# A WKV-and-mixture-of-experts kernel on one core: the last turn in one pass, the last tile's norm first in each queue at the half boundary, four zero products fewer, two routing buffers in PSUM

**Profile.** One profiled execution on the slowest core, in us unless ns is written; L12 is line 12 of the kernel. 1 busy time (PEld: TensorE's weight loads), 2 busy tenths in 40 slices (PEclk: granted clock), 3 DMA queues, 4 the chain that ended last, 5 costly groups with the idle time before them and its releaser, 6 DMA issues.

```text
span 274.6 us, 5114 instructions
## 1 busy us (share of the span) xinstructions
PE 248.9 (91%) x1555; PEld 215.7 (79%) x1555; DVE 142.3 (52%) x373; ACT 139.3 (51%) x275; POOL 164.4 (60%) x158
## 2 busy tenths in 40 slices
PE   6585799799999999999999869899999999998994
PEld 1333689698788787878888869898888888897994
DVE  4688855773627863595439633532423333323352
ACT  2874547435576536844694257236344353445331
POOL 5146542239685758576858484238795866789331
PEclk9759779999999999999999965999999999999998
DMA  6842450000505141423224052300415050700011
GB/s 186 254 138 63 131 165 27 2 0 5 141 31 135 59 130 43 113 81 99 73 51 123 21 155 57 115 2 0 122 53 145 30 157 16 223 27 1 2 38 38
DMA packets 43366, 22.34 MB, mean 81 GB/s; under 512 B 34128, under 2 KB 43344, under 8 KB 43344
## 3 DMA queue, kind: packets, MB, share of 16 engines
q1 hardware_dynamic: 42496, 21.63, 27.3%
q10 hardware_dynamic: 848, 0.43, 0.5%
HBM read 21.01 MB, written 1.05 MB: 80 GB/s over the span
## 4 chain that ended last, share of the span: by engine, by line
PE 51%; DVE 15%; issue 14%; POOL 10%; ACT 8%; DMA 1%; DVEq 1%; POOLq 0%; ACTq 0%
PE bank L712 27%; PE bank L733 17%; POOL wlo L373 5%; DVE t_sb L1074 3%; POOL t_lo L402 3%; DVE t_sb L1080 2%; DVE inv L948 2%; ACT normed L477 2%; POOL rstd L381 2%; PE bank L670 2%; ACT t_hi L571 1%; DVE bank L937 1%; PE bank L629 1%; PE bank L719 1%; PE bank L748 1%
## 5 line engine op out<-in xcount | busy, mean ns | idle before, releaser
L402 POOL TENSOR_TENSOR t_lo<-t_sb,t_hi 128x256 fp32r<-128x256 f32 (+1 forms) x65 | 64.5, 992 | 81.5 <-ACT t_hi L571 74.0
L373 POOL TENSOR_TENSOR wlo<-raw,whi 128x768 fp32r<-128x768 f32 x48 | 88.3, 1841 | 15.9 <-ACT whi L536 15.8
L712 PE MATMUL bank<-h_hi,whi 128*128 128x256 f32 (+1 forms) x264 | 95.1, 360 | 2.9 <-POOL wlo L373 1.7
L712 PE MATMUL bank<-h_lo,whi 128*128 128x256 f32 (+1 forms) x264 | 90.2, 341 | 0.0
L712 PE MATMUL bank<-h_hi,wlo 128*128 128x256 f32 (+1 forms) x264 | 89.6, 340 | 0.0
L1074 DVE TENSOR_TENSOR t_sb<-bank,s_sb 128x256 f32<-128x256 f32 (+1 forms) x66 | 35.9, 544 | 94.9 <-PE bank L719 46.9
L571 ACT ACTIVATE t_hi<-t_sb 128x256 fp32r<-128x256 f32 (+1 forms) x66 | 33.9, 513 | 99.1 <-DVE t_sb L1080 99.1
L712 PEld LDWEIGHTS bank<-h_hi,whi 128*128 128x128 f32 x264 | 52.6, 199 | 8.0 <-issue 2.7
L712 PEld LDWEIGHTS bank<-h_hi,wlo 128*128 128x128 f32 x264 | 52.2, 198 | 5.3
L712 PEld LDWEIGHTS bank<-h_lo,whi 128*128 128x128 f32 x264 | 52.3, 198 | 3.9
L733 PE MATMUL bank<-whi,t_hi 128*128 128x256 f32 x192 | 51.2, 295 | 0.3 <-ACT t_hi L571 0.3
(11 more groups left out here) (115 smaller groups left out, 196.9 us busy)
## 6 DMA issues: line engine op xcount, KB each, us to landing
raw<-in_L_ffn_w_gate_dram SPq DMA_DIRECT2D x16, 384.0 KB
raw<-in_L_ffn_w_up_dram SPq DMA_DIRECT2D x16, 384.0 KB
raw<-in_L_ffn_w_down_dram SPq DMA_DIRECT2D x48, 128.0 KB
out_dram<-x SPq DMA_DIRECT2D x4, 256.0 KB, 2.4
x_sb<-in_x_dram SPq DMA_DIRECT2D x1, 512.0 KB, 7.7
ctx_tile<-in_ctx_dram SPq DMA_DIRECT2D x4, 128.0 KB, 5.2
x_sb<-in_x_dram SPq DMA_DIRECT2D x1, 256.0 KB, 3.6
ctx_sb<-in_ctx_dram SPq DMA_DIRECT2D x1, 256.0 KB, 6.0
```

The costliest lines, as they stand in the source:

```text
L373: pool.tensor_tensor(split_view(wlo, slot, part), raw_parts(slot, part), split_view(whi, slot, part).bitcast(F32), ALU.subtract).then_inc( ...
L402: pool.tensor_tensor(t_lo[k % 2][:, c], t_sb[:, c], t_hi[k % 2][:, c].bitcast(F32), ALU.subtract).then_inc(t_lo_ready, 1)
L712: last = nc.tensor.matmul(ps[:, c], up_weight(w, slot, part, k, j), h[:, k, tokens], start=(i == 0), stop=(i == len(terms) - 1))
```

**Old kernel.**

| | us |
|---|---|
| median of 3 runs | 275.34 |
| lowest, highest | 273.87, 275.37 |
| the profiled execution, own time | 276.37 |
| span of its profile | 274.6 |
| PE busy in the span | 248.9 (91%) |
| PE weight loads busy | 215.7 (79%) |
| DVE busy | 142.3 (52%) |
| ACT busy | 139.3 (51%) |
| POOL busy | 164.4 (60%) |

**Reference program.**

```python
def _wkv(w, u, k, v):
    def step(carry, kv_t):
        p, q, o = carry
        kt, vt = kv_t
        no = jnp.maximum(o, u + kt)
        A = jnp.exp(o - no)
        E = jnp.exp(u + kt - no)
        y = (A * p + E * vt) / (A * q + E)
        no2 = jnp.maximum(w + o, kt)
        A2 = jnp.exp(w + o - no2)
        E2 = jnp.exp(kt - no2)
        return ((A2 * p + E2 * vt, A2 * q + E2, no2), y)
    ...

def _L0_ffn_ref(hidden_states, gate_w, w_gate, w_up, w_down):
    ...
    probs = jax.nn.softmax(x @ gate_w, axis=-1)
    w, sel = jax.lax.top_k(probs, K)
    w = w / jnp.sum(w, axis=-1, keepdims=True)
    ...
    g = jnp.einsum('ech,ehi->eci', xg, w_gate)
    u = jnp.einsum('ech,ehi->eci', xg, w_up)
    y = jnp.einsum('eci,eih->ech', jax.nn.silu(g) * u, w_down).reshape(E * C, H)
    out = jnp.zeros((T + 1, H), x.dtype).at[t_slot].add(w_slot[:, None] * y)
    return out[:T].reshape(B, S, H)

x = x + _L0_xattn_ref(16, 64, 256, w, u, _layernorm(x, axis=-1), ctx_2048)
x = x + _L0_ffn_ref(_layernorm(x, axis=-1), gate_w, w_gate, w_up, w_down)
```

**Patch.** Four things change. (1) The last turn of the second half runs over all 512 columns at once instead of in two passes: the outputs of the half's first pair of tiles are then added at the very end, too, and the last split of `t_lo` on DVE is over 512 columns. (2) At the half boundary the last tile's residual and its norm statistics stand before the first half's output on DVE, its reciprocal root stands before the first step's `t_lo` on POOL, and its norm stands one step earlier on ACT. (3) The matmuls by zero between the transposes of the first two units and that of the first unit's mixed values go from 7 to 3. (4) The routing buffers `replaced` (all tiles) and `rest` (the first two units) move from SBUF to PSUM, and on POOL two splits of the second group's weights (`wlo`) move behind the second unit's reciprocal root.

```diff
--- before.py
+++ after.py
@@ -145,8 +145,6 @@
         inv = sets("inv", lambda n: [P, n * PAIRS, S])
         mixed = sets("mixed", lambda n: [P, KT * n * P])
 
-        replaced = sets("replaced", lambda n: [P, n, E])
-        first_rest = [sb(f"first_rest{i}", [P, NT, E]) for i in range(2)]
         rank = sb("rank", [P, 1, E])
         top, neg_max = sets("top", lambda n: [P, n, TOP]), sets("neg_max", lambda n: [P, n])
         top_sum = sets("top_sum", lambda n: [P, 2, n])
@@ -197,7 +195,10 @@
         num_ps = [pairs(ps, n) for ps, n in zip(v_ps, (NT, NT, 1))]
 
         wts = [ps.rearrange("p (n e) -> p n e", e=E) for ps in logits_ps]
-        rest = [*first_rest, bank[7][:, 448:448 + E].rearrange("p (n e) -> p n e", e=E)]
+        rest = [ps.rearrange("p (n e) -> p n e", e=E) for ps in
+                (bank[4][:, 128:128 + NT * E], bank[1][:, 128:128 + NT * E], bank[7][:, 448:448 + E])]
+        replaced = [ps.rearrange("p (n e) -> p n e", e=E) for ps in
+                    (bank[4][:, 64:64 + NT * E], bank[1][:, 64:64 + NT * E], bank[7][:, 480:480 + E])]
 
 
         def y_tile(t):
@@ -244,11 +245,10 @@
...
         PASSES = (0, 1)
         WHOLE = (None,)
         HALF_STEPS = GROUPS * GT + TURN_STEPS
-        ALL_STEPS = 2 * HALF_STEPS + TURN_STEPS
+        ALL_STEPS = 2 * HALF_STEPS
         HALF_SPREADS = GROUPS + 2
 
         def steps_before(half, it):
@@ -391,8 +391,7 @@
                 split_low(0, part, 0)
             power(first, first.second_norm)
             split_low(0, 2, 0)
-            for part in range(3):
-                split_low(1, part, 1)
+            split_low(1, 0, 1)
 
             def product_low(n, k, p):
 
@@ -404,7 +403,7 @@
             def turn(half, it, passes, beside={}, split=(1, 2), leave_last=False):
                 for p in passes:
                     for k in range(TURN_STEPS):
-                        if not (leave_last and p == 1 and k == TURN_STEPS - 1):
+                        if not (leave_last and k == TURN_STEPS - 1):
                             product_low(steps_before(half, it) + (p or 0) * TURN_STEPS + k, k, p)
                         for stage in beside.get((p or 0, k), []):
                             stage()
@@ -419,15 +418,18 @@
 
             third, last = later(2), later(LATER[-1])
             power(second, second.second_norm)
+            for part in range(1, 3):
+                split_low(1, part, 1)
             turn(0, 0, PASSES, {(0, 0): [lambda: power(third, third.first_norm)]}, split=(2,))
             with pool.Fori(0, TURNS - 1) as again:
                 chain.enter(again, 2)
                 later_turn(again + 1)
             chain.leave(TURNS - 1)
-            turn(1, 0, PASSES, {(0, 0): [lambda: power(last, last.second_norm)], (0, 2): [lambda: keep_low(last)]})
+            power(last, last.second_norm)
+            turn(1, 0, PASSES, {(0, 2): [lambda: keep_low(last)]})
             with pool.Fori(1, TURNS - 1) as it:
                 turn(1, it, WHOLE)
-            turn(1, TURNS - 1, PASSES, split=(1,), leave_last=True)
+            turn(1, TURNS - 1, WHOLE, split=(1,), leave_last=True)
 
 
         @block.scalar
@@ -595,14 +597,13 @@
             later_turn(1)
             with act.Fori(2, TURNS) as it:
                 later_turn(it, later_routed(it))
-            turn(1, 0, PASSES, {(0, 0): [lambda: take_route(later_routed(LATER[-2]))],
-                                (0, 1): [lambda: norm_h(last)],
+            turn(1, 0, PASSES, {(0, 0): [lambda: take_route(later_routed(LATER[-2])), lambda: norm_h(last)],
                                 (0, 2): [lambda: take_h(last)],
                                 (0, 3): [lambda: route_exps(last_routed), lambda: fetch_silu(TURNS * 2 - 1)],
                                 (1, 0): [lambda: take_route(last_routed)]})
             with act.Fori(1, TURNS - 1) as it:
                 turn(1, it, WHOLE)
-            turn(1, TURNS - 1, PASSES, split=(1,))
+            turn(1, TURNS - 1, WHOLE, split=(1,))
 
 
         @block.tensor
@@ -719,7 +720,7 @@
                 nc.tensor.matmul(w_ps[:, columns(p)], spread[:].rearrange("p e i -> p (e i)")[:, bass.ds(group * P, P)],
                                  route[:, tokens_of(half, p)], start=True, stop=True).then_inc(w_turned, 1)
 
-            def down(n, p, slot, j, odd, group, last_of=None):
+            def down(n, p, slot, j, odd, group, last=False):
 
                 if j == 0:
 
@@ -737,10 +738,10 @@
                     product(t, t_hi, wlo)
                 pe.wait_ge(t_lo_ready, n + 2)
                 for t in tiles:
-                    last = product(t, t_lo, whi, last_of is not None and t % NT == NT - 1)
-                    if last_of == 0 and t == NT - 1:
-                        last.then_inc(y_ready, 1)
-                last.then_inc(down_done, 1)
+                    done = product(t, t_lo, whi, last and t % NT == NT - 1)
+                    if last and t == NT - 1:
+                        done.then_inc(y_ready, 1)
+                done.then_inc(down_done, 1)
 
             def keep_clock(count):
 
@@ -750,7 +751,7 @@
             def start_sum(m):
                 nc.tensor.matmul(y_ps[m][:], zeros_bf[:, 0:P], zeros_bf[:], start=True, stop=False)
 
-            def turn(half, it, passes, beside={}, after={}, then_pass=None):
+            def turn(half, it, passes, beside={}, after={}):
 
 
                 first_turn = it == 0
@@ -783,7 +784,7 @@
                             pe.wait_ge(h_lo_kept, NT)
                             project(n + 1, 1, 0, 0, 0, 0, GROUPS)
                         elif not last_turn:
-                            project(n + 1, half, then_pass, 0, 0, 0, group + 2)
+                            project(n + 1, half, None, 0, 0, 0, group + 2)
                         for stage in beside.get((p or 0, k), []):
                             stage()
                         if first_turn and k == 0:
@@ -793,7 +794,7 @@
                         if k > 0:
                             down(n - 1, p, (k - 1) // GT, (k - 1) % GT, (k - 1) % 2, group + (k - 1) // GT)
                         elif p == 1:
-                            down(n - 1, 0, 1, GT - 1, 1, None, last_of=1 if last_turn else None)
+                            down(n - 1, 0, 1, GT - 1, 1, None)
                         elif not first_turn:
                             down(n - 1, 1 if it == 1 else None, 1, GT - 1, 1, None)
                         for stage in after.get((p or 0, k), []):
@@ -812,7 +813,7 @@
             for u in first_units:
                 turn_kv(u)
             pe.wait_ge(inv_ready, 1)
-            keep_clock(7)
+            keep_clock(3)
             turn_mixed(first)
             keep_clock(12)
             turn_h(first)
@@ -832,13 +833,13 @@
                  {(0, 5): [lambda: turn_parts(second_routed)]})
             for it in range(1, TURNS):
                 later_turn(it)
-            down(HALF_STEPS - 1, None, 1, GT - 1, 1, None, last_of=0)
+            down(HALF_STEPS - 1, None, 1, GT - 1, 1, None, last=True)
             turn(1, 0, PASSES, {(0, 1): [lambda: turn_h(last)], (0, 2): [lambda: logits(last_routed)]},
                  {(0, 3): [lambda: ranks(last_routed)], (0, 5): [lambda: turn_parts(last_routed)]})
             for it in range(1, TURNS - 1):
-                turn(1, it, WHOLE, then_pass=0 if it == TURNS - 2 else None)
-            turn(1, TURNS - 1, PASSES)
-            down(ALL_STEPS - 1, 1, 1, GT - 1, 1, None, last_of=1)
+                turn(1, it, WHOLE)
+            turn(1, TURNS - 1, WHOLE)
+            down(ALL_STEPS - 1, None, 1, GT - 1, 1, None, last=True)
 
 
         @block.vector
@@ -1116,9 +1117,9 @@
                 later_turn(again + 1)
             chain.leave(TURNS - 1)
 
+            add_mixed(last)
             dve.wait_ge(y_ready, 1)
             add_output(0, 0)
-            add_mixed(last)
             dve.wait_ge(down_done, HALF_STEPS + 2)
             turn(1, 0, PASSES, {(0, 0): [(lambda q: add_output(0, q), 1)],
                                 (0, 2): [(h_low, last), (largest, last_routed)],
@@ -1127,16 +1128,13 @@
             with dve.Fori(1, TURNS - 1) as it:
                 turn(1, it, WHOLE)
 
-            def first_output(q):
-                dve.wait_ge(down_done, ALL_STEPS - TURN_STEPS + 2)
-                add_output(1, q)
-
-            turn(1, TURNS - 1, PASSES, {(1, 1): [(first_output, 0)]})
+            turn(1, TURNS - 1, WHOLE)
             dve.wait_ge(t_hi_ready, ALL_STEPS + 1)
             dve.wait_ge(t_lo_ready, ALL_STEPS)
             dve.wait_ge(down_done, ALL_STEPS)
-            c = columns(1)
-            nc.vector.tensor_tensor(t_lo[1][:, c], t_sb[:, c], t_hi[1][:, c].bitcast(F32), ALU.subtract).then_inc(t_lo_ready, 1)
+            nc.vector.tensor_tensor(t_lo[1][:], t_sb[:], t_hi[1][:].bitcast(F32), ALU.subtract).then_inc(t_lo_ready, 1)
+            dve.wait_ge(y_ready, 2)
+            add_output(1, 0)
             dve.wait_ge(down_done, ALL_STEPS + 2)
```

**After the run.** Faster: a run takes 1.3% less time than it did.

The changed kernel took 270.82 us (median of 4 runs, 270.4 to 271.5) against 274.61 us before, run beside it: a ratio of 0.9865 (95% interval 0.9821 to 0.9908), about 3.7 us faster. Run again beside other kernels it gave 0.9871 (0.9831 to 0.9911). The profiled execution took 270.84 us, its span is 269.1 us.

A forecast was written before the change was run, and what follows sets the result against it. The prediction took TensorE to bound the kernel nearly everywhere; 5 us off at the half boundary, 1.1 us at last turn and end and 1.2 us at the start sum to 7.3 us, giving 268.0 us, range 264.5 to 271.8 us.

The forecast's parts named there:

- The boundary: Half boundary: norm moved forward removes 2.5 us idle and clock holds, routing still costs about 2 us; 5 us off.
- The last turn: Second half's last turn: PE's 1.3 us loss and 0.6 us work go, end costs 0.8 us; net 1.1 us off.
- The start: Start: mask falls from 1.51 to about 0.2 us, zero products give 0.6 us, splits return most; net 1.2 us off.
- the strongest way to slower: Start and boundary: shorter zero products drop clock, first turn 5 us longer, boundary gains only 2.5 us; 278 us.

**Why the direction was right, and the gain half of what I forecast.**

I forecast 7.3 us off; 3.7 us came. The changed kernel is faster above all because the last turn has no waits of PE any more (1.7 us in the profiles, with its longer end) and because PE no longer waits for the last tile's norm at the half boundary (1.4 us where the clock holds in both kernels). The start adds about 0.5 us, less than it varies from one execution to the next. These lengths from the profiles come to 3.6 us; each part measured alone gave something else, as said below. The gain is half of the forecast because I counted 5 us for the boundary, most of it for a fall of the clock that one profiled execution of the kernel before had and another had not. The time lay in my range all the same because the range was wide, not because the terms were right.

**The boundary: the wait was right, the clock's part was not.** I took 5 us off: 2.5 us of idle time and some 4.5 us for the clock, less 2 us for the routing chain. All of that was read from one profiled execution of before, in which the clock fell to half in that stretch (20.19 us, mean clock 0.75). In another execution of the very same kernel the stretch took 16.46 us at 1.00, and with the last turn alone changed it took 16.47 us at 1.00, with the same waits of PE. The new order took 15.08 us. So the order is worth 1.4 us where the clock holds in both: PE's waits of 1.7 us for the norm and 0.8 us for DVE's product behind it went, 0.5 us for a weight split and 0.8 us more for the last tile's low part came in their place. The step that failed is that the clock falls with the old order and holds with the new one. Changed alone, the boundary gave nothing (ratio 1.0028, 0.9981 to 1.0076); in its profile the clock fell behind PE's wait of 1.1 us for the low part, and the stretch took 17.39 us. That the clock held at the boundary in both profiles of the whole change was no merit of my reasoning. With the wait for the low part and the one for the ranks (0.7 us where the clock held) taken away as well, the boundary changed alone gave 2.8 us (ratio 0.9898).

**The last turn: right, and a little larger.** I said that PE's loss of 1.3 us to POOL's splits goes, that its work falls by 0.6 us, and that the end gets 0.8 us longer: 1.1 us. From the last route product of the turn before to PE's end the stretch went from 40.13 to 37.89 us (2.24 us), and the end from 3.37 to 3.91 us (0.54 us more): 1.7 us. Changed alone it gave 1.2 us (ratio 0.9955, 0.9923 to 0.9987).

**The start: signs right, both sides too small, the net not resolved.** I said that the mask falls from 1.51 to 0.2 us and the zero products give 0.6 us, and that the splits in front of the first `t_lo` give most of it back: 1.2 us off. The mask took 0.20 us. I had left out the second cast (0.77 to 0.22 us). Over five profiles with the old start and three with the new one, the first route product came at 34.4 and 32.0 us on the mean, 2.4 us earlier, and the first product over 512 columns at 65.6 and 65.1 us: 1.9 us were given back and 0.5 us stayed, where single profiles with the new start lie between 63.2 and 66.9 us. Changed alone, the start made the kernel slower (ratio 1.0065, 1.0015 to 1.0115), with a fall of the clock at the boundary in its profile (19.78 us). With the splits in their old place and the rest as changed, the kernel took 268.02 us: the new place costs 2.5 us by the ratios, of which 2.0 us are there at an equal clock (32.14 against 30.15 us for the first turn, both at 1.00); in both profiles of the changed kernel the clock also fell behind PE's wait of 1.9 us for the first `t_lo`. So this part of the change, which I had counted as a small gain, is where the most was left to take. The fall that I named as the strongest way to slower, from the shorter zero products, did not come: with three of them and the splits put back, the first turn ran at 1.00.

**Why the buffers matter.** DVE's mask, from SBUF to SBUF, took 1.51 us while POOL ran two weight splits, and 0.20 us from PSUM beside the same splits; the cast took 0.77 and 0.22 us. From SBUF with POOL idle, the same mask of a later unit took 0.17 us; the long ones end 0.04 to 0.06 us after the split beside which they started. So they were held until the split had ended. With POOL's splits in the old place, SBUF buffers cost 3.3 us (ratio 0.9895 against 0.9775), of which 1.9 us are these two operations; the rest went with a lower clock in that kernel's profile. The Trainium skill, "SBUF — State Buffer", section "Who interferes with whom", says that VectorE in a two-port mode and GpSimd share one pair of ports, which the one that issues first holds for its whole instruction while the other is blocked, and lists casts and tensor-scalar operations among those that can enter such modes; "VectorE: DVE Perf Modes", section "Why PSUM operands drop a tier", in the Trainium skill as well, says that an operand in PSUM keeps an operation out of the two-port modes. By that rule the durations should be long only from SBUF, and only behind a split that runs already; the traces agree. With the buffers in PSUM there was then no reason left to keep the splits away from the routing: POOL stood idle for 6.38 us just there in the changed kernel, and with the splits put into that gap DVE was not held up.

**What the parts do not add up to.** Each measured alone against the kernel before, boundary (+0.8 us), last turn (-1.2 us) and start (+1.8 us) sum to 1.4 us more, while together they gave 3.7 us less. In the profiles of the boundary alone and of the start alone the clock fell at the boundary (17.39 and 19.78 us), in those of the whole change it did not (15.08 and 15.09 us). That goes with the sign; what decides whether it falls is not settled.

**What to carry to other kernels.**

A stretch in which the clock is low is no basis for a sum until a second execution shows it low too: size the idle time and the clock apart, and count the clock only by the share of executions that lose it. When a change removes a conflict between two engines, look at once whether the order that avoided the conflict is still needed: here the engine's idle time of 6.4 us showed where the work belonged. Small waits count as well as the large one: PE's waits of 0.5 and 1.1 us at the boundary were enough to go with a fall, and with the longer of them and one for the ranks taken away the times lay between 271.24 and 273.17 us, against 272.54 to 277.25 us with it.

**What the runs showed of the hardware.**

The same instructions behind the same wait went with two clocks: the last tile's first logits products, behind a wait of PE of 1.15 us, slowed from 0.28 to 0.38 us apiece with the boundary alone changed, and stayed at 0.26 us behind 1.14 us in the whole change. PE's waits before them in the boundary were the same in both (1.1 and 0.5 us), so neither the size of these waits nor the buffers, which are first used later in that stretch, explain it by themselves.

What sorts the profiles is the moment at which the boundary comes. I count from the clock's last rise at the start (43.30 us in the changed kernel) to the transposes of the last tile's mixed values (153.00 us). Among the kernels with the new order and its wait of 1.1 us the clock fell in three profiles, at 111.4 to 111.9 us by this count, and held in five, at 109.4 to 109.7 and at 119.2 to 119.9 us. The kernel before fell once, at 114.3 us, and held once, at 111.4 us; with the last turn alone changed, in the same old order, it held at 112.0 us. Among the first eight the buffers sort as well (three in SBUF, five in PSUM), but the start changed alone had its buffers in PSUM and fell, and the kernel before had them in SBUF and held. The moment differs between executions of one kernel, too. That the moment is the cause is not shown, for no run moved the boundary by a set time and nothing else: with three zero products instead of seven before the new order it came earlier in the execution, but at 111.9 us by the count, and fell again (274.08 us, 270.71 to 275.0). The Trainium skill, "TensorE: Matmul & The Clock Gate", section "What's actually happening", says that the watch over PE's activity runs freely and is not restarted by a kernel. That would make a fall depend on when the waits come, and the order of these profiles agrees with it.

An operation on 128x64 elements that takes 0.17 us from SBUF took 1.51 us beside GpSimd: the size of a small operation says nothing of its price when another engine's long one holds what it needs.
